# Adding two result buffers through SBUF instead of by a copy and an accumulating DMA

## The diff under test

After the last expert the weight buffers `up` and `down` are free. The new end of the kernel views the first 1250 rows of each result buffer as 128 partitions of 5000 numbers, cuts these into pieces of 2048, 2048 and 904 columns, and loads the even buffer into `up[0..2]` once expert 30's add has landed, and the odd buffer into `down[0..2]` once expert 31's add has landed. VectorE adds each pair in place, and SyncE stores each sum to `out`. The copy by SyncE and the accumulating DMA by GpSimd are gone, and expert 31 adds to `acc_odd`, as the other odd experts do.

```diff
--- before.py
+++ after.py
@@ -2288,8 +2288,10 @@
         chosen_ready = b.sem("e_chosen_ready")
         tag_ready = b.sem("e_tag_ready")
         scattered = [b.sem(f"e_scattered{i}") for i in range(2)]
-        copied = b.sem("e_copied")
-        added = b.sem("e_added")
+        even_loaded = [b.sem(f"e_even_loaded{c}") for c in range(3)]
+        odd_loaded = [b.sem(f"e_odd_loaded{c}") for c in range(3)]
+        stored = [b.sem(f"e_stored{c}") for c in range(3)]
+        summed = b.sem("e_summed")
         turned = b.sem("e_turned")
         rows_ready = b.sem("e_rows_ready")
         mid_done = b.sem("e_mid_done")
@@ -2305,6 +2307,15 @@
 
 
 
+
+        def flat(dram):
+            return dram[0:N, :].rearrange("n c -> (n c)").rearrange("(p m) -> p m", p=P)
+
+        PIECE = DC * D
+        pieces = []
+        for c in range(3):
+            cols = slice(PIECE * c, min(PIECE * (c + 1), N * D // P))
+            pieces.append((cols, *(w[c][:, :, :].rearrange("p c n -> p (c n)")[:, 0:cols.stop - cols.start] for w in (up, down))))
 
         @block.sync
         def _(sp):
@@ -2324,9 +2335,19 @@
                     inputs.load(sp, 1, e + RING, k)
                     sp.wait_ge(tag_ready, e + 1)
                     load_rows(e + RING, k)
-            sp.wait_ge(scattered[1], 16 * (E // 2 - 1))
-            sp.dma_start(out_rows.rearrange("n c -> (n c)").rearrange("(q m) -> q m", q=16),
-                         acc_odd[0:N, :].rearrange("n c -> (n c)").rearrange("(q m) -> q m", q=16)).then_inc(copied, 16)
+            sp.wait_ge(mid_done, E)
+            sp.wait_ge(scattered[0], 16 * (E // 2))
+            for c, (cols, even, odd) in enumerate(pieces):
+                sp.dma_start(even, flat(acc_rows)[:, cols]).then_inc(even_loaded[c], 16)
+            sp.wait_ge(down_ready, E)
+            sp.wait_ge(scattered[1], 16 * (E // 2))
+            for c, (cols, even, odd) in enumerate(pieces):
+                sp.dma_start(odd, flat(acc_odd)[:, cols]).then_inc(odd_loaded[c], 16)
+            for c, (cols, even, odd) in enumerate(pieces):
+                sp.wait_ge(summed, c + 1)
+                sp.dma_start(flat(out_rows)[:, cols], even).then_inc(stored[c], 16)
+            for c in range(len(pieces)):
+                sp.wait_ge(stored[c], 16)
 
         @block.gpsimd
         def _(pool):
@@ -2337,18 +2358,10 @@
                         pool.wait_ge(join.acc_stored[i], 16 * ((NG + 1 - i) // 2))
                 if e >= 2:
                     pool.wait_ge(scattered[e % 2], 16 * (e // 2))
-                if e == E - 1:
-                    pool.wait_ge(scattered[0], 16 * (E // 2))
                 pool.indirect_dma_start(
-                    out=(acc_rows if e == E - 1 else (acc_rows, acc_odd)[e % 2])[:, :],
+                    out=(acc_rows, acc_odd)[e % 2][:, :],
                     out_offset=bass.IndirectOffsetOnAxis(ap=tags[:, e % RING, 1:2].bitcast(U32), axis=0),
                     in_=out[e % 2][:, :], in_offset=None, compute_op=ALU.add).then_inc(scattered[e % 2], 16)
-            pool.wait_ge(copied, 16)
-            pool.wait_ge(scattered[1], 16 * (E // 2))
-            pool.dma_start(out_rows.rearrange("n c -> (n c)").rearrange("(q m) -> q m", m=2000),
-                           acc_rows[0:N, :].rearrange("n c -> (n c)").rearrange("(q m) -> q m", m=2000),
-                           accum_op=ALU.add, max_dma_last_dim=8000).then_inc(added, 16)
-            pool.wait_ge(added, 16)
 
         @block.scalar
         def _(act):
@@ -2461,6 +2474,10 @@
                     expert(i, k, False)
             for k in range(RING):
                 expert(E // RING - 1, k, True)
+            for c, (cols, even, odd) in enumerate(pieces):
+                dve.wait_ge(even_loaded[c], 16)
+                dve.wait_ge(odd_loaded[c], 16)
+                dve.tensor_tensor(even, even, odd, ALU.add).then_inc(summed, 1)
 
         @block.tensor
         def _(pe):
```

## What the kernel has to compute

```python
def _moe(x, Wg, W1, b1, W2, b2):             # N = 32 experts, K = 2
    probs = jax.nn.softmax(x_flat @ Wg, axis=-1)
    vals, idx = jax.lax.top_k(probs, K)
    ...
    buf = jnp.zeros((N * C, D), x.dtype).at[dest].set(x_flat[token], mode='drop')
    buf = buf.reshape(N, C, D)
    h = jax.nn.relu(jnp.einsum('ncd,ndh->nch', buf, W1) + b1[:, None, :])
    o = (jnp.einsum('nch,nhd->ncd', h, W2) + b2[:, None, :]).reshape(N * C, D)
    gathered = o[jnp.minimum(dest, N * C - 1)]
    w = vals.reshape(BTK) * keep.astype(x.dtype)
    y_flat = jax.ops.segment_sum(gathered * w[:, None], token, num_segments=BT)
    ...
x = x + gnn(xn) + mix(xn)
x = x + moe(layernorm(x))                     # the output, (1250, 512)
```

## Where the time went without the edit

| what | value |
|---|---|
| time, median of 3 runs | 1857.82 us (1850.99 to 1858.28) |
| profiled execution, its own time | 1843.84 us |
| profiled execution, span | 1842.1 us |
| TensorE busy | 1628.2 us, 88% of the span |
| VectorE busy | 1035.0 us, 56% |
| DMA traffic | 200.39 MB, mean 109 GB/s |
| mean granted TensorE clock | 0.953 |
| last DMA (`acc_rows` onto `out`) | issued at 1823.99 us of the span |

### Profiler output for the unedited kernel

One profiled execution on the slowest core, in us unless ns is written; L12 is line 12 of the kernel. 1 busy time (PEld: TensorE's weight loads), 2 busy tenths in 40 slices (PEclk: granted clock), 3 DMA queues, 4 the chain that ended last, 5 costly groups with the idle time before them and its releaser, 6 DMA issues. The chain is left out here.

```text
span 1842.1 us, 25716 instructions
## 1 busy us (share of the span) xinstructions
PE 1628.2 (88%) x8978; PEld 1340.3 (73%) x8978; DVE 1035.0 (56%) x2333; ACT 485.6 (26%) x882; POOL 188.1 (10%) x183
## 2 busy tenths in 40 slices
PE   4889668879999889999999999999999883899993
PEld 3777333337888679988889888998898773788882
DVE  7336769985554255645544554555467765455551
ACT  3122100013332021212211221122133322455551
POOL 0800000000000044410000000000100112121121
PEclk8999889988999999999999999999999986899996
DMA  5001540004442143312011210111110217799995
GB/s 154 1 0 35 208 169 18 18 18 172 171 171 92 53 125 95 100 55 88 24 42 47 70 47 30 53 49 36 40 58 27 71 61 268 248 332 329 335 315 129
DMA packets 97809, 200.39 MB, mean 109 GB/s; under 512 B 5757, under 2 KB 8573, under 8 KB 97685
## 3 DMA queue, kind: packets, MB, share of 16 engines
q1 hardware_dynamic: 75758, 150.53, 24.3%
q0 software_dynamic: 8592, 22.45, 5.1%
q10 hardware_dynamic: 13399, 26.64, 4.2%
HBM read 148.94 MB, written 55.77 MB: 111 GB/s over the span
## 5 line engine op out<-in xcount | busy, mean ns | idle before, releaser
L580 PE MATMUL c_acc<-c_src_hot,c_dst_hot 125*128 125x313 bf16 x852 | 146.7, 313 | 53.8 <-DVE c_src_hot L550 38.6
L580 PEld LDWEIGHTS c_acc<-c_src_hot,c_dst_hot 125*128 125x128 bf16 x852 | 66.2, 108 | 134.3 <-DVE c_src_hot L550 103.7
L550 DVE TENSOR_SCALAR c_src_hot<-g_side_no,g_col 125x625 bf16<-125x625 f16 x426 | 137.4, 383 | 0.0
L1583 ACT ACTIVATE a_score<-a_score,a_shift 125x1254 f32<-125x1254 f32 x40 | 53.9, 1348 | 301.6 <-DVE a_shift L1677 301.6
L2427 DVE TENSOR_TENSOR e_down_lo<-e_weights,e_down_hi 128x512 fp32r<-128x512 f32 x128 | 79.9, 687 | 81.9 <-ACT e_down_hi L2374 81.8
L2487 PEld LDWEIGHTS e_mid_bank<-e_rows_t,e_weights 128*128 128x128 f32 x1024 | 122.0, 196 | 3.7 <-ACT e_rows_t L2357 0.2
L2487 PE MATMUL e_mid_bank<-e_rows_t,e_weights 128*128 128x98 f32 x1024 | 121.6, 278 | 0.0
L1781 PE MATMUL a_bank_c<-xnT_hi,a_query_w_hi 128*128 (+1 forms) x320 | 93.6, 293 | 9.0 <-DVE a_query_w_lo L1643 9.0
L1781 PE MATMUL a_bank_c<-xnT_lo,a_query_w_hi 128*128 (+1 forms) x320 | 91.7, 287 | 0.0
L1781 PE MATMUL a_bank_c<-xnT_hi,a_query_w_lo 128*128 (+1 forms) x320 | 91.4, 285 | 0.0
L1822 PE MATMUL a_bank_a<-a_value_hi,a_prob_t_hi 125*125 125x512 f32 x200 | 81.2, 406 | 0.0
(11 more groups left out here) (401 smaller groups left out, 3865.7 us busy)
## 6 DMA issues: line engine op xcount, KB each, us to landing
e_weights<-in_L_ffn_W SPq DMA_DIRECT2D x64, 1024.0 KB, 14.0
a_count<-counts_dram SPq DMA_DIRECT2D x40, 305.2 KB
a_hold<-hidden_dram ACTq DMA_DIRECT2D x18, 500.0 KB
hidden_dram<-a_hold ACTq DMA_DIRECT2D x15, 500.0 KB
slots_in_dram<-c_zero_rows SPq DMA_DIRECT2D x1, 6296.5 KB
e_rows<-slots_in_dram SPq DMA_DIRECT2D x32, 196.8 KB
f_query_raw<-in_L_gnn_Wq SPq DMA_DIRECT2D x4, 1024.0 KB
f_key_raw<-in_L_gnn_Wk SPq DMA_DIRECT2D x4, 1024.0 KB, 8.0
```

The source lines that it names most:

```text
L550: dve.tensor_scalar(src_hot[:, ring, k, :], edges.side_no[:, :], edges.col[:, bass.ds(r * SUB + k, 1)], None, ALU.is_equal).then_inc(hot_r ...
L580: ins = pe.matmul(acc[w % 2][:, i, 0:cols.stop - cols.start], dst_hot[:, ring, :, k], src_hot[:, ring, k, cols], start=opens and k == 0, s ...
L1583: act.activation(score[t][:, :], score[t][:, :], ACT.Exp, bias=shift[:, t:t + 1], scale=SCALE).then_inc(exp_done, 1)
```

## Measured

About level: a run takes 0.3% less time than it did.

The changed kernel took 1845.45 us (median of 22 runs) against 1852.57 us for the kernel before (22 runs). The ratio is 0.997, with a 95% interval of 0.9957 to 0.9984: of 1852.57 us that is 5.6 us less, 3.0 to 8.0. One run of each kernel was disturbed (1946.38 and 4109.01 us) and is left out of the ratio.

The account below looks back on a forecast made before the run. DMAs, not compute, were taken to set the end: even buffer in by 1822, odd by 1829, last sum near 1831, stores 4 to 5 us, so 1835 to 1836 against 1838.9. Forecast 1854 us, range 1845 to 1861.

Parts of the forecast that it names:

- Sign and class: Whole kernel: about 3 to 4 us less; chance 0.77 within 0.5%, 0.17 faster by more, 0.06 slower.
- removing two waits: Kernel's end: expert 30's add lands near 1813 without the copy beside it; expert 31's add no longer waits for it.
- The sum itself: From expert 30's add through loads, additions and stores: the end at 1835 to 1836 against 1838.9 us.
- Expert 31's add was put at 7 us: Last expert's add: issued near 1812, 7 us beside the even loads, halfway between 4.44 and 9.63, landing at 1819.
- The odd buffer was to be in SBUF: Odd loads: begin at 1819, get half the engines at first, and are in by about 1829 us.
- The last sum: VectorE's last addition at the kernel's end: ready near 1831 us.
- the last store was to land: Final stores: some 1.5 MB left, 4 to 5 us with the latency, so 1835 to 1836 us.
- the 335 of the expert stage: Loads into SBUF: taken at the expert stage's 335 GB/s, so 2.56 MB need 7.6 us.
- The 3.2 us behind the last landing: Between the accumulating DMA's landing at 1838.9 and the span's end: 3.2 us remain.
- The way to end slower: Final loads and stores: 7.7 MB through one queue at the copy's 2.5 MB in 10.9 us, giving 1864; slower had chance 0.06.
- VectorE's additions: Sums at the kernel's end: 2.75, 2.75 and 1.2 us for the pieces, from 0.687 us per 512 columns, mostly under the loads.

## Review

### Why the prediction was right, and which steps of it were not

The prediction was 1854 us, 1845 to 1861, most likely no difference over 0.5%, with 3 to 4 us less worked out. The kernel took 1845.45 us, 5.6 us less than before (ratio 0.997, 0.9957 to 0.9984). Sign and class hold; the level of 1854 started from the median of three early runs of the kernel before, 1857.82 us, while 22 runs gave 1852.57, so most of the distance between 1854 and 1845.45 is that.

**The main cause.** The gain is the end of the kernel done in SBUF instead of in DRAM. With the loads, the VectorE sums and the stores alone, and the last expert adding where it did before, the kernel took 1846.48 us (ratio 0.9975, 0.9959 to 0.9992), and the tail, from expert 30's add to the end of the span, fell from 33.6 to 28.1 us, 5.5 of the 6.3 us. With only the last expert's target changed, so that it adds to the odd rows while the copy and the accumulating DMA stay, the time was 1850.71 us, ratio 1.0006 (0.9992 to 1.002), the tail 33.3 us. Two things make up the 5.5 us. Behind the last landing 0.4 us remain instead of 3.2 (2.8 us), since the last DMA is no longer GpSimd's and GpSimd's closing drain is long over. And the last pass starts 2.6 us earlier (12.9 us after expert 30's add, not 15.4), nearly all of it because expert 30's add landed in 7.4 us beside loads into SBUF and took 9.6 beside the copy in DRAM (8.9 and 9.1 in two more traces with the copy, so that 1.5 to 2.3 us are the copy's). The last pass itself gained nothing: 14.8 us of loads, additions and stores for the accumulating DMA's 14.9. Adding inside a DMA is slow, as that DMA landed in 10.1 us when its sum was left out and nothing else changed; but what the way through SBUF saves there it spends on storing the sums. How the 5.5 us divide is read from one trace of that kernel; no run kept the sum in SBUF and gave the last store to GpSimd, or took away the copy alone.

**That the change gains by removing two waits** held in the sum, and only in part as the cause. The prediction reckoned the end as expert 31's add no longer waiting for expert 30's, and expert 30's not sharing the engines with a copy. Both waits did go: expert 31's add was issued 3.4 us after expert 30's and not 10.4. With the target alone changed this gave nothing, because the copy that had run under the first wait then ran behind the add for 10.5 us, and the accumulating DMA started 15.2 us after expert 30's add instead of 15.4. Once the sum is in SBUF the target is worth 0.8 to 0.9 us of tail (28.1 to 27.2 and 27.3), and the times do not tell it apart (0.9975 and 0.9969 with overlapping intervals): the last pass then starts 3.1 us earlier and takes 2.1 us longer (16.9 us), since the even loads run into it. So of the 3.7 us by which the last landing came earlier, 2.7 were there with expert 31's add still waiting for expert 30's. The prediction did not ask what each wait was worth alone.

**The sum itself**, from expert 30's add to the last landing, held term by term. Expert 31's add was put at 7 us beside the loads and took 6.36 (7.11 in a second trace). The odd buffer was to be in SBUF 20.5 us after expert 30's add and was after 20.3. The last sum was expected after 22.5 us and came after 22.7 (1836.1); the last store was to land after 26.5 to 27.5 and did after 26.7. Landing against landing the gain was 30.4 - 26.7 = 3.7 us, the predicted 3 to 4. Two errors cancel in it: the loads ran at 420 GB/s, not at the 335 of the expert stage, but they were slow to start: issued from 1818.15 us on, they and expert 31's add moved 184 GB/s in the stretch from 1819 to 1821 us and 382 in the next. That these two explain the match is a reading of this trace and was not tried.

**The 3.2 us behind the last landing** were left standing, and that is the step that failed: the prediction took the distance from the last landing to the span's end as a constant, and it is 0.6 us after the change, so the tail fell by 6.3 us and not 3.7. The engine that issued the last DMA in software, GpSimd, closes with a drain, 2.75 us when it starts after the landing. In the changed kernel it issues nothing after expert 31's add, and its drain ended at 1824.5 us, long before the stores. The share of this was tried: with SyncE waiting for the accumulating DMA in the kernel before, the time from that DMA's issue to the end fell from 18.1 to 16.6 us (1.5 us), while the time of the whole kernel did not move measurably (ratio 0.9991, 0.9975 to 1.0007). The drain then ended 1.4 us after the landing, so starting it earlier hid only about half of it; it was off the path altogether only in the kernels where GpSimd issued nothing after expert 31's add.

**The way to end slower**, loads and stores at the copy's pace, did not come: the copy reads and writes DRAM and took 10.2 to 10.9 us for 2.5 MB, while the loads from DRAM to SBUF ran at 419 to 432 GB/s over stretches of 2 us. The 1864 us that the prediction gave for it lay outside its own range, which ended at 1861. The Trainium skill's page "DMA: Bandwidth & Descriptors", section "Specifications", gives 435 GB/s as the ceiling of the fabric to SBUF; over those stretches the loads of this trace stay under it, by 1 to 4%.

**VectorE's additions** were put at 2.75 us for 2048 columns by scaling 0.687 us for 512; they took 2.29. Scaling multiplies four times a part that does not grow with the columns; from these two durations it is about 0.15 us, an estimate. The Trainium skill's page "VectorE: DVE Perf Modes", in the section "The TRN2 errata — SBUF-src ops pay a fixed extra latency per instruction", has 691 and 2291 ns measured for float32 additions of 512 and 2048 columns; the trace agrees, with 2291 ns. As the prediction said, they lie mostly under the loads: what is exposed of VectorE is the 2.3 us from the last load's landing (1833.8) to the last sum.

### What to carry to other kernels

Before a wait at the end of a kernel is removed, follow what ran under it: here the removed wait alone gave 0.2 us of tail, because the copy it had hidden took its place. Adding two DRAM buffers by an accumulating DMA cost 4.8 us more than copying 2.5 MB, but the same sum through free SBUF tiles, with full-rate loads, VectorE and stores, took just as long (14.8 us). What it gained was around it: no copy in DRAM beside the last adds, and a last DMA that is not GpSimd's, so that 0.4 to 0.6 us and not 3.2 follow its landing. Compare whole passes, and not the rate of one DMA. And where a change is worth a few us of 1850, measure from an instruction just ahead of it to the end: that length repeated within 0.1 us in two traces of the changed kernel, while the moment it starts from differed by 3.3 us between these two and by 10 us over all seven traces.

### What the runs showed of the hardware

- A DMA that adds in DRAM kept the engines as busy as plain loads did (share 1.05 to 1.07, against 0.99 to 1.02) and moved 218 to 222 GB/s over stretches of 4 us; as a plain copy from the same queue and in the same rows it took 10.1 us instead of 14.9.
- 2.5 MB loaded into SBUF, added by VectorE in three pieces and stored took 14.8 us from the first load's issue to the last landing; the accumulating DMA took 14.9 to 15.0.
- GpSimd's drain at a block's end ended 1.3 to 1.4 us after the last landing in its queue in the four traces where it began before that landing (6.19 to 16.38 us long), and took 2.75 us in the three where it began after it. SyncE's took 7 ns after it had waited for its stores.
- A 98-row add in DRAM landed in 4.4 to 4.6 us alone, in 6.4 to 7.4 beside loads into SBUF, and in 8.9 to 9.6 behind a copy from DRAM to DRAM that was issued 2.3 us (2.4 in one trace) ahead of it. Where the copy was issued 1.1 us after the add instead, the add landed in 4.7 us (one trace); loads into SBUF issued 1.2 to 1.3 us after the add did slow it, to 6.4 and 7.1.
